# Delta-rule attention stream: the old-state half of the output products ahead of the state product

## What was changed

In `chain_y` the two products alternated pair by pair, behind `chain_s`. Now `chain_y_state` does the old-state product of all head pairs ahead of `chain_s`, and `chain_y_new` adds the product with the new values behind it, with `start` set on the first pair alone and `stop` on the last. The wait for the gates, which use banks S and Y, moves along with the wait for the read of the previous output into `chain_y_state`.

```diff
+            def chain_y_state(c):
+                pe.wait_ge(kgqg_ready, c + 1)
+                if c >= 1:
+                    pe.wait_ge(yc_ready, c)
+                if bat(c) == 1:
+                    pe.wait_ge(gate_ready, 4 * (tau(c) + 1))
+                for hp in range(HP):
+                    for h in range(2):
+                        mm(ps[Y_BANK][head[h], hp * CK:(hp + 1) * CK], st[head[h], bat(c), hp, :], qg[head[h], c % RING, hp, :],
+                           start=(hp == 0), stop=False, skip_group_check=True)
+
             def chain_s(c):
                 pe.wait_ge(w_ready, c + 1)
                 pe.wait_ge(kd_ready, c + 1)
                 if c >= 1:
                     pe.wait_ge(s_ready, c)
-                if bat(c) == 1:
-                    pe.wait_ge(gate_ready, 4 * (tau(c) + 1))
                 for hp in range(HP):
...
-            def chain_y(c):
+            def chain_y_new(c):
                 pe.wait_ge(p_ready, c + 1)
-                if c >= 1:
-                    pe.wait_ge(yc_ready, c)
                 for hp in range(HP):
                     for h in range(2):
-                        o = ps[Y_BANK][head[h], hp * CK:(hp + 1) * CK]
-                        mm(o, st[head[h], bat(c), hp, :], qg[head[h], c % RING, hp, :], start=True, stop=False, skip_group_check=True)
-                    for h in range(2):
-                        o = ps[Y_BANK][head[h], hp * CK:(hp + 1) * CK]
-                        last = mm(o, w[head[h], hp, :], pT[head[h], c % RING, hp, :], start=False, stop=True, skip_group_check=True)
+                        last = mm(ps[Y_BANK][head[h], hp * CK:(hp + 1) * CK], w[head[h], hp, :], pT[head[h], c % RING, hp, :],
+                                  start=False, stop=(hp == HP - 1), skip_group_check=True)
                 last.then_inc(y_ps, 1)
...
                 if ok(c):
+                    chain_y_state(c)
                     chain_s(c)
-                    chain_y(c)
+                    chain_y_new(c)
```

## The computation

```python
def step(S, xs):
    kt, vt, qt, at, bt = xs
    v_old = jnp.einsum('bhij,bhj->bhi', S, kt)
    upd = vt - at[..., None] * v_old
    dS = upd[..., :, None] * kt[..., None, :]
    S = jnp.clip(at[..., None, None] * S + bt[..., None, None] * dS, -5.0, 5.0)
    ot = jnp.einsum('bhij,bhj->bhi', S, qt)
    return (S, ot)
```

## Where the time went without the edit

| | |
|---|---|
| median of 3 runs | 1525.04 us (1522.62 to 1531.57) |
| profiled execution | 1527.8 us, its span 1526.2 us |
| TensorE matmul busy | 1239.6 us (81%) |
| TensorE weight load busy | 1031.4 us (68%) |
| VectorE busy | 1195.4 us (78%) |
| ScalarE busy | 869.3 us (57%) |
| GpSimd busy | 629.8 us (41%) |
| from 700 to 1300 us: TensorE | 562.33 us busy of 600, granted clock 1.00 |

### Its profile

One profiled execution on the slowest core, in us unless ns is written; L12 is line 12 of the kernel. 1 busy time (PEld: TensorE's weight loads), 2 busy tenths in 40 slices (PEclk: granted clock), 3 DMA queues, 4 the chain that ended last, 5 costly groups with the idle time before them and its releaser, 6 DMA issues.

```text
span 1526.2 us, 58204 instructions
## 1 busy us (share of the span) xinstructions
PE 1239.6 (81%) x25618; PEld 1031.4 (68%) x25618; DVE 1195.4 (78%) x1849; ACT 869.3 (57%) x1751; POOL 629.8 (41%) x632
## 2 busy tenths in 40 slices
PE   5376789988864176999989989999999999999881
PEld 3232555655433166889889889889889889888771
DVE  4689799888998468788788778778778778788715
ACT  3266577766766054566666666566566665664430
POOL 2077100000176253545545545545545545544320
PEclk9599899999998597999999999999999999999985
DMA  9234344333469532323323323323323323321100
GB/s 291 43 140 158 116 145 155 142 128 136 157 189 162 108 84 45 67 50 71 71 48 71 70 49 71 71 49 71 71 48 71 70 52 68 70 57 43 29 8 4
DMA packets 250785, 135.39 MB, mean 89 GB/s; under 512 B 213875, under 2 KB 231546, under 8 KB 250496
## 3 DMA queue, kind: packets, MB, share of 16 engines
q1 hardware_dynamic: 244576, 119.65, 29.4%
q0 software_dynamic: 5952, 11.97, 4.4%
HBM read 68.78 MB, written 64.49 MB: 87 GB/s over the span
## 4 chain that ended last, share of the span: by engine, by line
PE 49%; ACT 8%; DVE 5%; issue 3%; POOL 0%; POOLq 0%; ACTq 0%; DVEq 0%
PE PS L830 8%; PE PS L914 5%; PE PS L952 4%; PE PS L928 4%; PE PS L925 4%; PE PS L815 4%; PE PS L891 4%; PE PS L842 3%; PE PS L901 3%; PE PS L856 3%; PE PS L877 3%; ACT gam L1018 3%; PE PS L869 3%; ACT gate L1084 2%; PE PS L941 2%
## 5 line engine op out<-in xcount | busy, mean ns | idle before, releaser
L612 DVE SCALAR_TENSOR_TENSOR conv<-PS,taps,conv 128x1023 f32<-128x1023 f32 (+2 forms) x288 | 362.6, 1280 | 41.2 <-ACT conv L541 34.3
L507 PE MATMUL PS<-xT,w_qkv 128*128 128x512 f32 x384 | 196.7, 638 | 60.2 <-DVE conv L612 45.6
L507 PEld LDWEIGHTS PS<-xT,w_qkv 128*128 128x128 f32 x384 | 71.3, 201 | 142.6 <-DVE conv L612 68.8
L1150 POOL TENSOR_TENSOR nv<-nv,k_norm 128x512 f32<-128x512 f32 x64 | 66.8, 1044 | 239.5 <-ACT nv L1025 239.5
L541 ACT ACTIVATE conv<-PS,taps 128x1024 f32<-128x1024 f32 x96 | 106.6, 1110 | 72.2 <-PE PS L507 71.1
L1205 DVE TENSOR_REDUCE rows_x<-prod 128x2 f32<-128x2 f32 (+18 forms) x304 | 131.0, 431 | 10.4
L1139 POOL TENSOR_TENSOR kg<-kq,gb 128x512 f32<-128x512 f32 x64 | 82.0, 1281 | 137.2 <-PE PS L928 125.8
L1074 ACT ACTIVATE yc<-PS 128x512 f32<-128x512 f32 x64 | 38.2, 598 | 166.2 <-PE PS L928 166.2
L830 PE MATMUL PS<-kq 64*64 64x128 f32 x2048 | 130.6, 278 | 2.4 <-DVE pT L1261 2.2
L928 PE MATMUL PS<-pT,w 64*64 64x64 f32 x2048 | 124.7, 219 | 0.9 <-issue 0.9
L551 ACT ACTIVATE act_out<-conv,conv_bias 128x1024 f32<-128x1024 f32 x96 | 110.2, 1148 | 26.2 <-DVE conv L612 26.1
(11 more groups left out here) (218 smaller groups left out, 3016.7 us busy)
## 6 DMA issues: line engine op xcount, KB each, us to landing
qkv_scratch<-act_out SPq DMA_DIRECT2D x96, 512.0 KB, 2.7
kq<-qkv_scratch SPq DMA_DIRECT2D x128, 256.0 KB, 4.0
v_in<-qkv_scratch SPq DMA_DIRECT2D x64, 256.0 KB, 5.3
moe_in<-zero SPq DMA_DIRECT2D x8, 320.0 KB, 7.3
rows_in<-moe_in POOLq DMA_DIRECT2D x8, 320.0 KB, 4.4
moe_out<-rows_out POOLq DMA_DIRECT2D x8, 320.0 KB, 3.2
res<-in_x SPq DMA_DIRECT2D x8, 256.0 KB, 6.0
w<-in_w SPq DMA_DIRECT2D x1, 2048.0 KB, 14.6
```

The lines of the kernel that those rows point to most:

```text
L507: last = mm(ps[2 * (u % 3) + half][:], w[:, a, hp * P:(hp + 1) * P], xT[:, b * T + half * 512:b * T + (half + 1) * 512], start=True, stop= ...
L612: d.scalar_tensor_tensor(out=out, in0=pair_of(u)[:, 0:T - s], scalar=taps[:, hp, a, TAPS - 1 - s:TAPS - s], in1=out, op0=ALU.mult, op1=ALU ...
```

## On the chip

The kernel now needs 0.72% less time.

The kernel after takes 1516.94 us (median of 8 runs, 1512.63 to 1521.89), the kernel before 1527.15 us (median of 8, 1522.62 to 1536.42). The ratio is 0.9928, 95% interval 0.9902 to 0.9954: 11.0 us off 1525, with an interval of 7.0 to 14.9 us. The profiled spans are 1526.2 and 1511.0 us.

What follows compares the result with a forecast made beforehand. TensorE was taken to bound the steady stream. The 12.7 us of waits for w, less perhaps half a microsecond given back, made 12.5 us off 1525.0 us: 1512.5 us, range 1509 to 1519.

Steps and rivals of the forecast that it cites:

- The wait is covered whole: Ahead of the state product: the old-state half, 0.93 us, needs no w and covers all 17 waits, each at most 0.8 us.
- The size of the sum: State product's waits until ScalarE has copied w out of PSUM: 12.7 us in 17 waits come off.
- What was given back: Perhaps half a microsecond lost where work now follows back to back; VectorE's 0.8 us earlier start eats into slack only.
- The strongest way to no gain: VectorE or ScalarE short of slack after the fourth chunk: equal wait one chunk later, near 1524 us; within 0.5% 0.11.
- The gates' wait stays: Old-state half must wait for all four gate groups, whose bank it writes, and inherits the 16.6 us in 16 waits.
- two kinds of gap: TensorE ahead of the state product: 12.7 us in 17 waits for w's copy, 16.6 us in 16 for the last gate activation.

## Looking back

### Why the prediction was right

**Main cause.** TensorE bounds the stream, and in every fourth chunk it stood idle until ScalarE had copied the new values w out of PSUM. The change puts 0.93 us of products that need no w into that gap, and the kernel takes 0.72% less time (ratio 0.9928, interval 0.9902 to 0.9954), 11.0 us. With the half ahead in those chunks alone the ratio was 0.9937; with it ahead in all the others 1.0008; with both halves behind the state product, only regrouped, 1.0001. So the place in those chunks is the cause, and neither the new grouping nor the new place in the other 48 chunks does anything that can be measured, to within 0.3%.

**The forecast and the time.** It was 12.5 us off 1525.0, so 1512.5 us, range 1509 to 1519; the kernel after took 1516.94 us. The kernel before took 1527.15 us beside it, and the ratio applied to 1525.0 gives 1514.0 us.

**The wait is covered whole: right.** The prediction said that the old-state half, 0.93 us, covers waits of at most 0.8 us. Of 17 waits for w with 12.7 us none is left. With half of the products ahead (0.47 us), 3.8 us of waits stayed in 14 pieces, and the ratio was 0.9958.

**The size of the sum: right within the interval, but the term was read too small.** The prediction took 12.7 us, the idle time of the matmul row, 0.79 us in the chunk shown. What such a chunk really gave up is read from start to start: from the product making w to the turn of the keys it was 4.74 us and is 3.81 us, 0.93 us less, all of the work moved; with half of it moved 4.27 us. The matmul rows last about 0.22 us each though they start 0.03 us apart (0.93 us for 32), so the last one's row reaches into the gap and hides some of it. The weight-load row of the kernel before showed this gap better, 0.93 us of idle time where the matmul row had 0.79, and 15.1 us in 17 waits against 12.7:

```profile
1050.08 1.01 PEld L914 LDWEIGHTS PS<-w,kd 64*64 64x64 f32 x32 [0.93 <-ACT w L1062]
```

```profile
PEld PS L914 <- issue: 28.0, 47, 1.6
...
PEld PS L914 <- ACT w L1062: 15.1, 17, 0.9
```

The first row of the last two shows the limit of that reading. Of its 28.0 us, 5.5 us stand in the 31 chunks behind the projection, where the matmul row has no idle time and where moved work gained nothing that shows; the other 22.5 us are in the gates' chunks. The Trainium skill, Perfetto Trace Analysis, section Tensor Engine Instruction (MATMUL, LD_WEIGHTS), says that the profiler estimates a matmul's end instead of observing it. By that, starts are the numbers to trust; this case agrees, since start to start gave 0.93 and 0.47 us for the whole and the half of the work moved.

**Luck in the number.** By starts the sum is 0.93 us in 16 chunks and 0.7 us in the first one, 15.6 us, which lies above the measured interval. The forecast of 12.5 us lies inside it because two errors worked against each other: the gap was taken too small, and so was what would be given back.

**What was given back: more than forecast.** The prediction allowed half a microsecond. Measured were 11.0 us of the 15.6, with an interval to 14.9. The traces, one of each kernel, show where part of it went. 14 of the 16 chunks without gates or projection have a turn of the keys behind them. Summed over these, the stretch from the product making w to the turn of the keys fell from 66.4 to 53.6 us, by 12.8 us. The rest of the same iterations, from that turn to the next product making w, grew from 104.1 to 107.9 us, by 3.8 us. That rest is also long in the other two kernels that fill the gap whole, 109.0 us with the half ahead in those chunks alone and 108.1 us with the gates' wait split. It stays short where the gap was not filled, 105.6 us with both halves behind the state product and 104.8 us with the half ahead in the other chunks only. So some of the gain is handed back in the iterations that made it. The trace names a releaser for 1.3 us alone, TensorE's waits for VectorE's transposes late in the stream. The others are short gaps without a releaser, and what makes them was not tried.

**The strongest way to no gain: it came only in small.** It was that VectorE or ScalarE would have too little slack behind the fourth chunk. VectorE's stretch without idle time did grow, from 20.2 to 24.5 us, and over the whole stream it waits less for TensorE when it makes the state (96.3 us in 48 waits before, 90.9 in 39 after). But some 10 us of idle time are left to it in each round of four chunks (11 before). TensorE met the new wait one chunk later twice, behind the fourteenth and the fifteenth of the 16 chunks, 0.66 us and 1.19 us where none and 0.5 us stood before.

**The gates' wait stays: right.** The prediction named two kinds of gap, those ahead of the state product. A third, larger one stood inside the gates, 22.1 us in 15 waits for ScalarE; the change does not touch it, and it is 22.0 us after. The wait ahead of the state product was 16.6 us and is 16.3 us, only in front of another product. The reason given, that the old-state half now waits for all four gate groups, was right too: waiting for three there and for the fourth in front of the state product took the wait to 2.8 us, and the kernel to 1504.63 us, a ratio of 0.9876 (0.9840 to 0.9911) to the one before.

### What to carry to other kernels

Where the bounding engine waits for another engine to evacuate its result, look for work behind that wait that does not need the result, and move just so much of it in front as the wait is long; in chunks where other work already stands there it gained nothing that showed (ratio 1.0008). Size such a gap on TensorE from start to start and not by the idle time of the matmul row, and take the sum as an upper bound: of 15.6 us in the gaps 11.0 us reached the end. When a product moves, split its waits anew: a wait taken over whole may ask for more than the product's own bank needs.

### What the runs showed of the hardware

Two products that accumulate into one bank cost the same done in pairs that alternate and as two runs of 32 records, also with another product's 32 between: 0.12 us for 4 records in the one and 0.93 us for 32 in the other, and 1.0001 (0.9972 to 1.003) as the ratio of the times. A trace can lack a whole kind of record: the mask product's 64 matmuls, 25.4 us in the trace before, are missing in the trace after while their weight loads are there. The busy time is 21.7 us lower, and 16.9 us of "issue" stand in front of the next product. The kernel with both products behind the state product lacks the same records, and its time is that of the kernel before.
